# Evictions of the products in F, and what follows them, one slot later in ScalarE's order

**Trace summary.** How to read it: one execution, slowest core, us unless ns; L and a number is a source line. 1 busy time by engine, 2 the same in 40 slices (tenths; PEclk the granted TensorE clock), 3 DMA queues, 4 the chain that set the end, 5 groups by cost and what they waited for, 6 DMA issues and landing times.

```text
span 722.5 us, 7519 instructions; the slowest of 8 cores (715.8 to 722.5 us)
## 1 busy us (share of the span) xinstructions
PE 455.3 (63%) x1736; PEld 182.3 (25%) x1736; DVE 639.1 (88%) x367; ACT 509.4 (71%) x574; POOL 343.2 (47%) x317
## 2 busy tenths in 40 slices
PE   1256634455664767665778868595968768676670
PEld 1234110011221312133333323241423223222220
DVE  4769987988888999999999998999999999999970
ACT  2448698887769788867676967666866768685750
POOL 2735867687666577635344544322331335421121
PEclk9757666565885977668799989899998999899865
DMA  8887057642992314251205432425333221244676
GB/s 227 188 203 205 1 135 177 194 133 66 195 192 87 88 59 96 109 152 53 60 29 116 147 88 61 87 56 108 70 73 74 58 59 64 68 88 66 110 116 117
DMA packets 35435, 77.17 MB, mean 107 GB/s; under 512 B 11328, under 2 KB 11584, under 8 KB 35392
## 3 DMA queue, kind: packets, MB, share of 16 engines
q1 hardware_dynamic: 27328, 51.52, 23.7%
q0 software_dynamic: 8064, 25.17, 21.9%
HBM read 66.20 MB, written 23.07 MB: 124 GB/s over the span
## 4 chain that ended last, share of the span: by engine, by line
DVE 30%; PE 20%; issue 19%; ACT 19%; SPq 5%; DMA 3%; POOL 2%; DVEq 1%; ACTq 0%; POOLq 0%
DVE grot L500 26%; ACT abar L647 9%; PE F L854 5%; PE F L833 5%; PE yp L893 5%; SPq L394 4%; DVE vps L457 2%; PE F L878 2%; DMA xh<-xin 2%; PE F L821 1%; ACT delta L634 1%; PE F L869 1%; ACT delta L628 1%; DMA y_st<-xin 1%; ACT sq L681 1%
## 5 line engine op out<-in xcount | busy, mean ns | idle before, releaser
L647 ACT ACTIVATE abar<-delta,nega 128x1024 f32<-128x1024 f32 (+1 forms) x288 | 295.3, 1046 | 91.6 <-DVE grot L500 90.2
L500 DVE TENSOR_TENSOR_SCAN grot<-abar,gcar,vps 128x1024 bf16<-128x1024 f32 (+1 forms) x160 | 309.7, 2005 | 14.5 <-ACT abar L647 11.6
L893 PE MATMUL yp<-grot,dgr 128*128 128x512 bf16 x512 | 186.4, 443 | 208.6 <-DVE grot L500 184.4
L500 DVE TENSOR_TENSOR_SCAN grot<-abar,win,vps 128x1024 bf16<-128x1024 f32 (+1 forms) x128 | 272.7, 2195 | 24.2 <-ACT abar L647 18.4
L893 PEld LDWEIGHTS yp<-grot,dgr 128*128 128x128 bf16 x512 | 45.6, 103 | 322.0 <-issue 300.7
L833 PE MATMUL F<-xnbf,wd_bf 128*128 128x512 bf16 x256 | 82.9, 457 | 11.5 <-POOL xnbf L996 11.5
L1068 POOL TENSOR_TENSOR sq<-sq 128x512 f32<-128x512 f32 x32 | 41.7, 1305 | 81.1 <-ACT sq L676 81.1
L1049 POOL COPY gcar<-grot 128x2 bf16<-128x2 bf16 x80 | 21.4, 268 | 110.9 <-DVE grot L500 110.9
L1073 POOL TENSOR_TENSOR xh<-xh,sq 128x512 f32<-128x512 f32 x32 | 41.3, 1291 | 65.8 <-ACT sq L683 65.5
L854 PE MATMUL F<-cos_bf,xnbf 128*128 128x512 bf16 x192 | 58.6, 435 | 4.2 <-ACT delta L628 3.7
L854 PE MATMUL F<-sin_bf,xnbf 128*128 128x512 bf16 x192 | 54.0, 407 | 0.0
(11 more groups left out here) (122 smaller groups left out, 526.6 us busy)
## 6 DMA issues: line engine op xcount, KB each, us to landing
out<-obuf POOLq DMA_DIRECT2D x22, 512.0 KB, 5.9
dgr<-dgm POOLq DMA_DIRECT2D x16, 512.0 KB, 6.7
xh<-xin SPq DMA_DIRECT2D x32, 256.0 KB, 3.8
out<-xh SPq DMA_DIRECT2D x32, 256.0 KB, 2.5
obuf<-xin SPq DMA_DIRECT2D x9, 512.0 KB, 5.6
y_st<-xin SPq DMA_DIRECT2D x6, 512.0 KB, 5.8
wd_bf<-wds POOLq DMA_DIRECT2D x8, 256.0 KB, 8.0
wo_st<-xin SPq DMA_DIRECT2D x4, 512.0 KB, 13.6
```

What stands on the lines that cost most here:

```text
L500: e.tensor_tensor_scan(out=grot[:, g + c0:g + c1], data0=abar[:, ab + c0:ab + c1], data1=vps[:, c0:c1], initial=first, op0=ALU.mult, op1=A ...
L647: e.activation(out=abar[:, ab + c0:ab + c1], in_=delta[:, par + c0:par + c1], func=AF.Exp, scale=nega[:, dt * NST + n:dt * NST + n + 1]).t ...
L893: t = e.matmul(yp[:, a:a + 512], dgr[:, (s % 2) * 2048 + n * P:(s % 2) * 2048 + (n + 1) * P], grot[:, g + a:g + a + 512], start=(n == 0), ...
```

**Starting point.**

- time, median of 3: 725.3 us
- profiled execution, its own time: 724.04 us
- its span on the slowest core: 722.5 us
- spans of the eight cores: 715.8 to 722.5 us
- VectorE busy: 639.1 us (88%)
- ScalarE busy: 509.4 us (71%)
- TensorE busy: 455.3 us (63%)
- GpSimd busy: 343.2 us (47%)
- mean granted TensorE clock on that core: 0.805 of full speed

**Task.**

```python
# per core: T rows of one sequence; x is layer-normed, then
delta = softplus(xn @ Wd.T + bd)                       # jobs "D"
a_bar = exp(-delta[:, :, None] * a_pos)                # a_pos = softplus(a_log) + 1e-4, 16 states
state = a_bar * state + delta * b_param * xn           # scan over t, per channel and state
y     = state.sum(-1)
attn  = y @ Wo.T + bo                                  # jobs "O"
real  = xn @ cos(theta + theta_noise)                  # jobs "F"
imag  = xn @ sin(phi + phi_noise)
out   = x + attn + sqrt(real**2 + imag**2)
```

**Patch.** The squares of an F job and the eviction of an O job stand in the slot of the job's last product plus 4 instead of plus 3, the magnitude at plus 7 instead of plus 6, and the two steps of the softplus one slot later in all units but 1 and 7. GpSimd's instructions that follow them move in its order in the same way. The last four of the O jobs placed by `FIN_AT`, the transposes' evictions and TensorE's own order are as before.

```diff
--- before.py
+++ after.py
@@ -90,6 +90,11 @@
 def delta_n(u):
 
     return DELTA_N.get(u, 1)
+
+
+def softplus_n(u):
+
+    return delta_n(u) + (6 if u in (1, 7) else 7)
 
 
 def jobs_from(Q):
@@ -710,13 +715,13 @@
             def behind(Q):
                 if Q in SINES_AT:
                     sines(*SINES_AT[Q])
-                kind, i = LAST.get(Q - 3, ("", 0))
+                kind, i = LAST.get(Q - 4, ("", 0))
                 if kind == "F":
                     squares(i)
                 elif kind == "O":
                     wo_evict(i, job_buf(("O", i)))
-                if last_f(Q - 6) >= 0:
-                    magnitude(last_f(Q - 6))
+                if last_f(Q - 7) >= 0:
+                    magnitude(last_f(Q - 7))
                 if Q in STAT_AT:
                     stat(STAT_AT[Q])
                 if Q == STAT_END:
@@ -729,7 +734,7 @@
                 if Q - 3 in WIN_AT:
                     win_evict(WIN_AT[Q - 3])
                 for i in range(8):
-                    if Q - 3 == PART_AT[6 * i + 5]:
+                    if Q - 4 == PART_AT[6 * i + 5]:
                         wo_evict(8 + i, job_buf(("O", 8 + i)))
                 if Q - 3 in FIN_AT:
                     i = 16 + FIN_AT[Q - 3]
@@ -778,9 +783,9 @@
                         y_out(s - 1, 0, T, u - 1)
                     if 16 * u + n in LEAD_E:
                         lead_exp(LEAD_E[16 * u + n])
-                    if 1 <= u <= 15 and n == delta_n(u) + 6:
+                    if 1 <= u <= 15 and n == softplus_n(u):
                         sp_exp(s + 1, 0, T, ("D", s + 1), vs_of(s + 1))
-                    if 1 <= u <= 15 and n == delta_n(u) + 7:
+                    if 1 <= u <= 15 and n == softplus_n(u) + 1:
                         sp_ln(s + 1, 0, T, vs_of(s + 1))
                     behind(16 * u + n)
             y_out(15, 512, T, 17)
@@ -1155,18 +1160,18 @@
                                 in_=wot[k * P:(k + 1) * P, :]).then_inc(ld_wo, 16)
                 if last_f(Q - 1) >= 0:
                     add_bo(last_f(Q - 1))
-                if last_f(Q - 3) >= 0:
-                    add_squares(last_f(Q - 3))
-                if last_f(Q - 6) >= 0:
-                    add_magnitude(last_f(Q - 6))
-                if LAST.get(Q - 3, ("", 0))[0] == "O":
-                    wo_out(LAST[Q - 3][1])
+                if last_f(Q - 4) >= 0:
+                    add_squares(last_f(Q - 4))
+                if last_f(Q - 7) >= 0:
+                    add_magnitude(last_f(Q - 7))
+                if LAST.get(Q - 4, ("", 0))[0] == "O":
+                    wo_out(LAST[Q - 4][1])
                 if Q + 2 in WIN_AT:
                     win_norm(WIN_AT[Q + 2])
                 if Q - 4 in WIN_AT:
                     cast_x(NS0 + WIN_AT[Q - 4])
                 for i in range(8):
-                    if Q - 3 == PART_AT[6 * i + 5]:
+                    if Q - 4 == PART_AT[6 * i + 5]:
                         wo_out(8 + i)
                 if Q - 3 in FIN_AT:
                     wo_out(16 + FIN_AT[Q - 3])
```

**After the run.** New time over old: 0.9834, so faster.

The changed kernel takes 712.72 us (median of 4 runs, 711.86 to 713.48) against 725.5 us for the kernel before (median of 4, 723.71 to 728.4), measured again beside it. The ratio is 0.9834, 95% interval 0.9812 to 0.9856: about 12 us, 1.7%, faster. The profiled execution took 711.86 us, with a span of 710.3 us on core 1, the same core as before. The eight cores have spans of 704.0 to 710.3 us; all of them are shorter than the shortest of before.

The account below looks back on a forecast made before the run. The prediction took VectorE's scans, waiting for ScalarE's abar, to bound the kernel's middle. Half of 9.8 us and nothing of the other 20.2 us gave 725.3 - 4.9 = 720.4 us, between 716.5 and 725.5.

Parts of the forecast that it names:

- What bounds the kernel: From 340 to 660 us: VectorE's scans bound; their idleness is 9.8 us waiting for abar, while ScalarE waits 23.3 us for TensorE.
- The one wait that was worked out: ScalarE's 4.57 us wait from 470.0 us: one more abar, about 1.15 us, fits; VectorE's 1.33 us idleness before 476.81 goes.
- Of 9.8 us I take half, 4.9 us: Scans' waits for abar from 340 to 660 us: half of the 9.8 us is taken as gain, 4.9 us.
- The hold: TensorE opening a job: product buffers free one slot later, so its 0.52 us wait may grow by up to about 2.27 us.
- Nothing of the other 20.2 us: Waits for abar outside the 340 to 660 us stretch: no gain taken from these 20.2 us of 30.0 us.
- The softplus, which the prediction named as moving along: ScalarE's order: softplus and output evictions move with the squares, so load per slot hardly changes; no separate size given.
- The way to the other side: Held TensorE jobs delay squares, scans wait for grot buffers: 0.4 us for some ten jobs, 729 us; chance of slower 0.16.

**Why the prediction missed the size.**

The prediction was 720.4 us, between 716.5 and 725.5 us, and faster. The kernel takes 712.72 us: the direction was right, the gain is 12 us instead of 4.9, and the range did not hold it.

Below, abar is the exponential that ScalarE computes for each of VectorE's scans. A slot is one abar and its scan, and a unit is 16 slots.

- **What bounds the kernel.** The prediction said that VectorE's scans set the end and that they stand idle because ScalarE waits for TensorE with abars behind it. The traces and runs bear this out. When each of the scans' waits for abar is put to the longest other wait of ScalarE in the 8 us ahead of it, 11.0 us of the 11.4 us in units 8 to 16 (mean of the eight cores) stood behind a wait for TensorE; after the change 2.9 us did. This assigns by nearness in time and is not proof by itself. With half of each F job's products left out and ScalarE's order untouched, the kernel took 715.9 us where the full one took 724.7 us.
- **The one wait that was worked out.** The forecast was that a further abar would fit into the 4.57 us in front of a square, and that 1.33 us of VectorE's idleness would go. It came true: the unit's 16 scans now run in one piece. One reading in it was off. The scan that frees the further abar's buffer was not over when ScalarE came free at 470.0 us; it ended at 471.0 us. After the change that abar waited 1.09 us for its buffer, and still fitted.
- **"Of 9.8 us I take half, 4.9 us": the first step that failed, a term that was too small.** The half was a discount for TensorE being held longer, and no row gave its size. On core 1, whose rows the prediction used, the units 8 to 15 (346 to 659 us) are shorter by 8.4 us; of the 9.8 us of waits for abar 7.0 us went. As a mean of the cores these units gave 8.9 us. The hold did show: TensorE's wait for the squares rose from 1.4 to 5.1 us. It did not come back as longer waits of ScalarE, which over squares, softplus and O fell from 58.1 to 30.7 us. The eviction that waits for the next job stands one slot later too. With the softplus left in its old slot that was not so, and the hold did come back, in front of the softplus.
- **"Nothing of the other 20.2 us": the second step that failed.** That sentence put every stretch but one at nothing without a reason. On core 1 the units ahead of unit 8 gave 3.8 us. As a mean of the cores, units 2 to 5 gave 3.5 us and the 512-wide unit 16, behind the stretch, 1.5 us; unit 6 took 2.2 us back. In unit 6 the scans' waits grew from 2.1 to 3.4 us on every core, and VectorE's multiply at its end took 2.15 instead of 1.22 us beside an add of GpSimd. The multiply went back to 1.22 us when GpSimd's order was put back; the added waits stayed, so they come from ScalarE's order.
- **The softplus, which the prediction named as moving along.** The prediction said of it only that the load per slot hardly changes. The change does not work without it. With the squares, magnitudes and O evictions moved and the softplus left, the kernel took 724.3 us, no gain clear of the noise; with the softplus moved alone it took 728.1 us, slower by 0.43% (0.19 to 0.67). In the first ScalarE's wait in front of the softplus rose to 34.5 us from 20.2, in the second its wait in front of the squares rose to 43.1 us from 28.1.
- **The way to the other side.** The prediction feared that held jobs delay later squares until the scans wait for `grot` buffers, and put that at 729 us. Half of this mechanism appeared when the softplus alone was moved: held jobs delayed the squares, and the kernel took 728.1 us. But the scans waited for abar (32.7 us as a mean of the cores, 28.4 before) and not for `grot` buffers (0.5 us, 1.3 before), so that the two times nearly agree is luck.

The main cause of the measured outcome: TensorE's jobs D (the softplus's product), F (the real and imaginary part, evicted as squares) and O (the output product) pass through one pair of PSUM buffers, and ScalarE evicts them in its own order between abars. Each eviction placed too early makes ScalarE wait for TensorE with the next abars behind it, and each one placed later hands its buffer on later. Moving squares, O evictions and softplus together by one slot keeps the chain in step and takes 27.4 us off ScalarE's waits (58.1 to 30.7 us); 8.9 us of the scans' waits for abar go with them (28.4 to 19.5 us), and 2.3 us of the scans' waits for the saved carries (3.9 to 1.6 us). Moving one kind makes the other the place of the wait. GpSimd's part is not needed: with it put back, the kernel took 710.1 us. The share of the units 2 to 8 is settled in part. With the softplus left in its old slot there, the kernel took 717.4 us, so that 5 us (0.9904 against 0.9834) hang on the softplus in them, 2.6 us of which are unit 8. Units 2 and 3, where F jobs have hardly begun, gave 1.8 us together, and 1.6 us with the softplus alone moved. Not tried is which of the squares and the O evictions counts for more, and whether two slots would be better than one.

The Trainium skill, PSUM — Partial Sum Buffer, section "Engine vs sequencer instructions", says that the queues of ScalarE, VectorE and GpSimd are strictly first in, first out. The trace agrees: before the change an abar whose buffer was free from 471.0 us on still stood behind a square that waited for TensorE until 474.57 us.

**What to carry to other kernels.**

Where an engine that works in order evicts several kinds of job from one ring of buffers, try moving their evictions together. Here a test of one kind alone showed nothing, or a loss, although the two together are worth 1.7%. Look for waits of the feeding engine in front of evictions whose successors the bounding engine needs, and count them in all stages, on all cores, before discounting. A discount needs a row as much as a gain does, and a stretch put at nothing needs a reason.

**What the runs showed of the hardware.**

A multiply of VectorE with two operands in SBUF and an add of GpSimd did not overlap: the later one paid. These are two places of the kernel before, GpSimd's row of the timeline first and then VectorE's.

```profile
460.88 2.01 POOL L1073 TENSOR_TENSOR xh<-xh,sq 128x512 f32<-128x512 f32 x1 [5.83 <-ACT sq L683]
...
460.53 1.23 DVE L457 TENSOR_TENSOR vps<-delta,xn 128x1024 f32<-128x1024 f32 x1
```

```profile
537.50 1.27 POOL L1068 TENSOR_TENSOR sq<-sq 128x512 f32<-128x512 f32 x1 [4.10 <-ACT sq L676]
...
537.55 2.32 DVE L457 TENSOR_TENSOR vps<-delta,xn 128x1024 f32<-128x1024 f32 x1
```

At 460.53 us the multiply into `vps` was first and took 1.23 us; GpSimd's add, which came 0.35 us behind it, took 2.01 us. At 537.55 us GpSimd's add had begun 0.05 us earlier and took 1.27 us; the multiply took 2.32 us, 1.09 us more, nearly the add's length. The kernel after shows the same in unit 6.

```profile
301.77 1.27 POOL L1073 TENSOR_TENSOR sq<-sq 128x512 f32<-128x512 f32 x1
```

```profile
301.98 2.15 DVE L462 TENSOR_TENSOR vps<-delta,xn 128x1024 f32<-128x1024 f32 x1
```

The change moved the add at 537.50 us away from the multiply: the gap from the last scan of unit 12 to the first of unit 13 fell from 2.60 to 1.51 us as a mean of the cores, while the gap from unit 9 to 10 rose from 1.65 to 2.59 us, so that nearly nothing is left of it in the units from 8 on; unit 6, above, lost 0.9 us by it. The Trainium skill, SBUF — State Buffer, section "Who interferes with whom", says that a VectorE instruction with two SBUF inputs contends with a GpSimd instruction that reads SBUF, and that the order of issue decides which of the two blocks; these rows agree, as the one that began later took 0.9 to 1.1 us longer on VectorE and 0.7 us longer on GpSimd (2.01 us, where the mean of these adds is 1.3 us).

With half of the F products left out TensorE was granted less clock: 0.765 to 0.778 of full speed on the eight cores in the old order, where the kernel before had 0.805 to 0.823.
